# Table differences as 128-row products fed by ScalarE copies, and own rows mixed on TensorE

### What does this kernel compute?

```python
x = x + cross_attention(_layernorm(x), ctx_1024, ...)
x = x + gated_ffn(_layernorm(x), ...)
x = x + _L1_xattn_ref(ctx_1024, _layernorm(x))     # per batch entry: _align_one
x = x + mixture_of_experts(_layernorm(x), ...)

def _align_one(small, large):            # small 77 x 128, large 512 x 128
    D = _pairwise_euclidean(small, large)
    R = _dtw_cost(D)                     # R[i,j] = D[i,j] + min(R[i-1,j], R[i,j-1], R[i-1,j-1])
    i_idx, j_idx, valid = _backtrack(R, T_small, T_large)   # argmin of diagonal, up, left
    contrib = small[i_idx] * valid[:, None]
    return zeros((T_large, d)).at[j_idx].add(contrib)
```

### What was edited?

- The tables WS and MM are now the lower halves of 128-partition tiles WT and MT. After each wave ScalarE copies the entries of one operand of each difference to partitions 64 to 127 (`rows_up`), one copy of two rows and two of one row. A difference is then one product over 128 rows with a matrix of plus and minus ones, and no longer a plus product and a minus product over 64 rows. `steps_between` and `meeting` wait for the copies (`up_ok`), and the copies of the last wave wait for the last `meeting`.
- `meeting` uses 128-row matrices with 64 output rows and no longer 64-row columns with one output row.
- GpSimd makes LESS, MORE, AHEAD, BACK and PICK in place of NEGF.
- The core's own rows are no longer picked out by GpSimd and added by VectorE: TensorE multiplies them by PICK into the bank of the expansion ahead of it, statistics and normalisation read that bank, and ScalarE copies it out.
- The addition of the epsilon ahead of the power moves from GpSimd to VectorE.

```diff
+            step.link(G.tensor_tensor(LESS[:, :], ident[:, 0:HB], ident[:, HB:P], ALU.subtract))
+            step.link(G.tensor_tensor(MORE[:, :], ident[:, HB:P], ident[:, 0:HB], ALU.subtract))
+            for lane, at in ((AHEAD, pf), (BACK, 32 + pf)):
+                step.link(G.memset(lane[:, :], 0.0))
+                step.link(G.tensor_scalar(lane[:, 0:1], ident[:, at:at + 1], -1.0, None, ALU.mult))
...
             def rstd_of(n, t0, t1, done):
 
-                step.link(G.tensor_scalar(std[:, n, t0:t1], mv[:, n, t0:t1, 1], LN_EPS, None, ALU.add))
                 G.tensor_tensor(rstd[:, n, t0:t1], std[:, n, t0:t1], less_half[:, 0:t1 - t0], ALU.pow).then_inc(done, 1)
 
+            for j in range(2):
+                ins = G.tensor_scalar(PICK[:, j, :], ident[:, :], core_c[:, j:j + 1], None, ALU.mult)
+            ins.then_inc(c_pick, 1)
             pool.wait_ge(x1_ok, 1)
             rstd_of(1, 0, half, pow_ok)
...
+            def rows_up(w):
+
+                at, m = w * CB, w % NM * CB
+                if w + 1 < NS:
+                    act.wait_ge(row_ok, w + 1)
+                else:
+                    act.wait_ge(sum_ok, NS)
+                    act.wait_ge(cd_ps, 1)
+                copy(WT[HB:P, 0:RW, at + 1:at + 1 + CB], WS[:, 0:RW, at:at + CB])
+                if w >= NM:
+                    act.wait_ge(along_ok, (w - NM) // 2 + 1)
+                ins = copy(MT[HB:P, 0, m:m + CB], WS[:, 1, at:at + CB])
+                if w + 1 < NS:
+                    act.wait_ge(m1_ok, w + 1)
+                    ins = copy(WT[HB:P, RW, at:at + CB], MM[:, 1, m:m + CB])
+                ins.then_inc(up_ok, 1)
+
             for w in range(NS):
                 if w == 1:
                     act.wait_ge(c_walk, 1)
+                rows_up(w)
                 if w % 2 == 0 and w >= 2:
                     signs(w // 2 - 1)
...
+                pe.wait_ge(up_ok, k + n)
                 if b >= 3:
                     pe.wait_ge(left_ok, b - 1)
-                for c, plus, minus in ((0, lambda r: WS[:, r, at + 1:at + 1 + nw], lambda r: WS[:, r, at:at + nw]),
-                                       (2 * CB, lambda r: WS[:, r + 1, at:at + nw], lambda r: MM[:, r, m:m + nw])):
-                    o = [PS[r * HB:(r + 1) * HB, DF[b], c:c + nw] for r in range(RW)]
-                    for r in range(RW if k + 1 < NS else 1):
-                        mm(o[r], ident[0:HB, 0:HB], plus(r), stop=False, skip_group_check=True)
-                    for r in range(RW if k + 1 < NS else 1):
-                        ins = mm(o[r], NEGF[:, :], minus(r), start=False, skip_group_check=True)
+                rows = range(RW if k + 1 < NS else 1)
+                for r in rows:
+                    mm(PS[r * HB:(r + 1) * HB, DF[b], 0:nw], LESS[:, :], WT[:, r, at + 1:at + 1 + nw], skip_group_check=True)
+                for r in rows:
+                    one, two = (MORE, MT[:, 0, m:m + nw]) if r == 0 else (LESS, WT[:, RW, at:at + nw])
+                    ins = mm(PS[r * HB:(r + 1) * HB, DF[b], 2 * CB:2 * CB + nw], one[:, :], two, skip_group_check=True)
                 ins.then_inc(along_ok, 1)
...
-            stir(7, 2)
+            pe.wait_ge(c_pick, 1)
+            at = [TILE.index(t) for t in range(Q)]
+            for q in range(QO):
+                for j in range(2):
+                    mm(PS[:, 7, q * D:(q + 1) * D], PICK[:, j, :], X[:, at[QO * j + q], :], start=q == 0 and j == 0, stop=False,
+                       skip_group_check=True)
             pe.wait_ge(ld_rows, 32)
             pe.wait_ge(pm_ok, 1)
             for q in range(QO):
-                ins = mm(PS[:, 7, q * D:(q + 1) * D], PM[:, q * P:(q + 1) * P], CKP[:, :])
+                ins = mm(PS[:, 7, q * D:(q + 1) * D], PM[:, q * P:(q + 1) * P], CKP[:, :], start=False, skip_group_check=True)
             ins.then_inc(e_ps, 1)
             stir(2, 7)
```

More of the change, by code:

```diff
@@ L188, in build @@
         DP = PT[0:HB, :, :, :].rearrange("p h c t -> p (h c t)")[:, 3 * SL:3 * SL + RW * W].rearrange("p (r n) -> p r n", r=RW)
-        WS = sb("WS", [HB, RW + 1, 1 + W + CB])
-        MM = sb("MM", [HB, RW, NM * CB])
+        WT = sb("WT", [P, RW + 1, 1 + W + CB])
+        MT = sb("MT", [P, RW, NM * CB])
+        WS, MM = WT[0:HB, :, :], MT[0:HB, :, :]
         US, LS = (sb(n, [P, 2, 2 * CB], F16) for n in ("US", "LS"))
@@ L195, in build @@
         jtmp = WS[0:2, 0, 0:W]
-        NEG, FARI, NEGF = sb("NEG", [P, P], F16), sb("FARI", [P, P], F16), sb("NEGF", [HB, HB])
+        NEG, FARI = sb("NEG", [P, P], F16), sb("FARI", [P, P], F16)
+        LESS, MORE, AHEAD, BACK = (sb(n, [P, HB]) for n in ("LESS", "MORE", "AHEAD", "BACK"))
         SEL = sb("SEL", [P, 4 * NI], F16)
-        T1 = QN
+        PICK = sb("PICK", [P, 2, P])
         FT = sb("FT", [P, NS, RW, NI])
@@ L255, in build @@
         dld = [sem(f"dld{w}") for w in range(len(CUTS) - 1)]
-        c_eps, var_ok, std_ok, kss_ok, kst_ok, qss_ok, qst_ok, pow_ok, pow2_ok, pow3_ok, x3_ok = map(sem, (
-            "c_eps", "var_ok", "std_ok", "kss_ok", "kst_ok", "qss_ok", "qst_ok", "pow_ok", "pow2_ok", "pow3_ok", "x3_ok"))
+        c_pick, c_eps, var_ok, std_ok, kss_ok, kst_ok, qss_ok, qst_ok, pow_ok, pow2_ok, pow3_ok, x3_ok = map(sem, (
+            "c_pick", "c_eps", "var_ok", "std_ok", "kss_ok", "kst_ok", "qss_ok", "qst_ok", "pow_ok", "pow2_ok", "pow3_ok", "x3_ok"))
         rsub_ok, rexp_ok = map(sem, ("rsub_ok", "rexp_ok"))
-        (sum_ok, left_ok, f_ok, fT_ps, fT_sb, ws_ok, v_ps2, along_ok, sign_ok, cd_ps, ci_ok, came_ps,
+        (sum_ok, row_ok, m1_ok, up_ok, left_ok, f_ok, fT_ps, fT_sb, ws_ok, v_ps2, along_ok, sign_ok, cd_ps, ci_ok, came_ps,
          hit_ok, b_ps, bs_ok, bT_ps, pm_ok, e_ps) = map(sem, (
-             "sum_ok", "left_ok", "f_ok", "fT_ps", "fT_sb", "ws_ok", "v_ps2", "along_ok", "sign_ok", "cd_ps", "ci_ok", "came_ps", "hit_ok", "b_ps", "bs_ok", "bT_ps", "pm_ok", "e_ps"))
+             "sum_ok", "row_ok", "m1_ok", "up_ok", "left_ok", "f_ok", "fT_ps", "fT_sb", "ws_ok", "v_ps2", "along_ok", "sign_ok", "cd_ps", "ci_ok", "came_ps", "hit_ok", "b_ps", "bs_ok", "bT_ps", "pm_ok", "e_ps"))
         (on2_ok, oxT_ps, oxT_sb, oxh_ok, oxl_ok, lg_ps, w_lo, w_hi, w_lo2, eg_ps, eu_ps, si_ok, ac_ok, y_ps, y_ok, st_out) = map(
@@ L426, in _ @@
             step.link(G.tensor_scalar(FARI[:, :], ident[:, :], FAR, None, ALU.mult))
-            step.link(G.tensor_scalar(NEGF[:, :], ident[0:HB, 0:HB], -1.0, None, ALU.mult))
+            step.link(G.tensor_tensor(LESS[:, :], ident[:, 0:HB], ident[:, HB:P], ALU.subtract))
[3 more added lines that the diff above has]
+                step.link(G.tensor_scalar(lane[:, 0:1], ident[:, at:at + 1], -1.0, None, ALU.mult))
             for n, c in enumerate((0, HB, 32, HB + 32)):
@@ L460, in _ @@
             rstd_of(2, half, Q, pow2_ok)
[L462 to L469, removed]
             pool.wait_ge(x3_ok, 1)
@@ L651, in _ @@
             nc.scalar.activation(warm[:, 0:1], warm[:, 1:2], ACT.Silu)
+            act.wait_ge(on2_ok, QO)
+            copy(XO[:, :, :].rearrange("p q d -> p (q d)"), PS[:, 7, 0:QO * D]).then_inc(xo_ok, 1)
             act.wait_ge(oxT_ps, 1)
@@ L674, in stats @@
                     ins = V.bn_aggr(mv[:, n, t, :], bst[:, n, t, :])
+                if n:
+                    step.link(ins)
+                    ins = V.tensor_scalar(std[:, n, t0:t1], mv[:, n, t0:t1, 1], LN_EPS, None, ALU.add)
                 ins.then_inc(done, 1)
@@ L900, in wave @@
                 for r in range(RW if k + 1 < NS else 1):
-                    step.mark(V.tensor_tensor(m[:, r, :], WS[:, r, at:at + CB], WS[:, r, at + 1:at + 1 + CB], ALU.min))
-                    step.wait()
+                    ins = V.tensor_tensor(m[:, r, :], WS[:, r, at:at + CB], WS[:, r, at + 1:at + 1 + CB], ALU.min)
+                    if r == 0:
+                        step.link(ins)
+                    else:
+                        ins.then_inc(m1_ok, 1)
+                        dve.wait_ge(m1_ok, k + 1)
                     if k == OUTER:
@@ L908, in wave @@
                     if r < RW - 1 and k + 1 < NS:
-                        step.mark(ins)
+                        ins.then_inc(row_ok, 1)
                         if k % 2 == 0 and k >= 4:
                             last_left((k - 4) // 2)
-                        step.wait()
+                        dve.wait_ge(row_ok, k + 1)
                 ins.then_inc(sum_ok, 1)
@@ L958, in _ @@
             dve.wait_ge(e_ps, 1)
[L959 to L962, removed]
+            mixed = PS[:, 7, 0:QO * D].rearrange("p (q d) -> p q d", d=D)
+            stats(mixed, 3, 0, QO, x3_ok)
             dve.wait_ge(x3_ok, 1)
@@ L965, in _ @@
             for t in range(QO):
-                normalise(XNO[:, t, :], XO[:, t, :], 3, t).then_inc(on2_ok, 1)
+                normalise(XNO[:, t, :], mixed[:, t, :], 3, t).then_inc(on2_ok, 1)
             dve.wait_ge(oxh_ok, 1)
@@ L1019, in add_out @@
                 dve.wait_ge(y_ps, e + 1)
+                if not e:
```

(9 more changed lines are left out.)

### What does the profiler show before the change?

One profiled execution on the slowest core, in us unless ns is written; L12 is line 12 of the kernel. 1 busy time (PEld: TensorE's weight loads), 2 busy tenths in 40 slices (PEclk: granted clock), 3 DMA queues, 4 the chain that ended last, 5 costly groups with the idle time before them and its releaser, 6 DMA issues.

```text
span 164.1 us, 2839 instructions; the slowest of 8 cores (161.2 to 164.1 us)
## 1 busy us (share of the span) xinstructions
PE 132.2 (81%) x1002; PEld 100.3 (61%) x1007; DVE 102.2 (62%) x417; ACT 46.2 (28%) x103; POOL 40.6 (25%) x100
## 2 busy tenths in 40 slices
PE   6997999998678599399999999993333349899992
PEld 1665779997567277176567677662221224789992
DVE  1566996036653648989898988355444453696552
ACT  3235535556309244111222111153000000331220
POOL 6960998896424200000000000015000002000000
PEclk9999999999999959855555555555555555999999
DMA  7799780000000000160000000000000000000001
GB/s 115 197 329 308 216 173 4 0 4 0 0 0 2 14 15 14 30 150 2 0 0 4 0 0 6 0 0 0 0 0 0 0 0 0 6 0 0 4 0 32
DMA packets 2246, 6.67 MB, mean 41 GB/s; under 512 B 334, under 2 KB 1464, under 8 KB 1976
## 3 DMA queue, kind: packets, MB, share of 16 engines
q1 hardware_dynamic: 2047, 6.18, 13.8%
q10 hardware_dynamic: 185, 0.31, 1.3%
HBM read 5.28 MB, written 1.21 MB: 40 GB/s over the span
## 4 chain that ended last, share of the span: by engine, by line
PE 59%; DVE 23%; issue 5%; DMA 5%; ACT 3%; POOL 2%; POOLq 0%; DVEq 0%; ACTq 0%; SPq 0%
PE PS L1036 55%; DVE hit L932 7%; DVE WS L906 3%; DMA cost_skewed<-PT 3%; DVE MM L901 2%; DMA PT<-cost_skewed 2%; DVE bst L671 2%; PE PS L1150 1%; POOL rstd L447 1%; ACT Q L479 1%; DVE X L790 1%; DVE mv L674 1%; PE PS L1073 1%; DVE XN L678 1%; DVE Q L743 1%
## 5 line engine op out<-in xcount | busy, mean ns | idle before, releaser
L1036 PE MATMUL PS<-WS,ident 64*64 64x128 f32 (+1 forms) x108 | 17.1, 404 | 3.4 <-DVE WS L906 2.8
L1036 PE MATMUL PS<-hs,blk 128*128 128x1 f16 x39 | 7.3, 187 | 14.2 <-DVE hit L932 14.2
L1036 PE MATMUL PS<-idle 128*128 128x512 bf16 (+1 forms) x41 | 16.7, 497 | 1.9 <-POOL idle L340 1.5
L932 DVE SCALAR_TENSOR_TENSOR hit<-JH,PS,FT 128x16 f32<-128x16 f32 x39 | 10.1, 259 | 12.0 <-PE PS L1036 12.0
L906 DVE TENSOR_TENSOR_SCAN WS<-MM,WS,PT 64x64 f32<-64x64 f32 x43 | 14.8, 343 | 1.5
L636 ACT ACTIVATE US<-PS,tiny 128x128 f16<-128x128 f32 (+1 forms) x14 | 5.1, 364 | 37.3 <-PE PS L1036 37.3
L1036 PEld LDWEIGHTS PS<-hs,blk 128*128 128x128 f16 x39 | 4.1, 105 | 17.4 <-DVE hit L932 17.4
L465 POOL TENSOR_SCALAR XO<-X,AR 128x128 f32<-128x128 f32 x2 | 1.2, 605 | 54.6 <-DVE FX L882 54.6
L1036 PEld LDWEIGHTS PS<-WS,ident 64*64 64x64 f32 x108 | 9.6, 201 | 5.4 <-DVE WS L906 4.2
L901 DVE TENSOR_TENSOR MM<-WS 64x64 f32<-64x64 f32 x53 | 11.3, 212 | 1.5
L479 ACT ACTIVATE XNT<-PS 128x256 f32<-128x256 f32 x5 | 1.9, 383 | 35.3 <-PE PS L1428 28.2
(11 more groups left out here) (256 smaller groups left out, 306.5 us busy)
## 6 DMA issues: line engine op xcount, KB each, us to landing
MW<-in_moe_dram SPq DMA_DIRECT2D x1, 2048.0 KB, 13.4
MW<-in_moe_dram SPq DMA_DIRECT2D x1, 1028.0 KB, 16.0
cost_skewed<-W13L SPq DMA_DIRECT2D x2, 448.0 KB, 4.8
wi<-in_ffn_dram SPq DMA_DIRECT2D x1, 576.0 KB, 7.3
PT<-cost_skewed SPq DMA_DIRECT2D x1, 416.0 KB, 5.0
AR<-in_rest_dram SPq DMA_DIRECT2D x1, 258.0 KB, 5.3
X<-in_x_dram SPq DMA_DIRECT2D x2, 128.0 KB, 2.8
AF<-in_first_dram ACTq DMA_DIRECT2D x1, 243.5 KB, 5.0
```

The lines of the kernel that those rows point to most:

```text
L932: V.scalar_tensor_tensor(hit[:, :, :], JH[:, :, :], came, bc(FT[:, i // RW:i // RW + NB, i % RW, i // RW].unsqueeze(2), [P, NB, 2]), ALU.i ...
L1036: return nc.tensor.matmul(o, l, r, start=start, stop=stop, **kw)
```

### How long did it take before?

| what | value |
| --- | --- |
| median of 3 runs | 165.85 us (165.68 to 165.87) |
| the profiled execution: its time, its span on core 0 | 165.85 us, 164.1 us |
| TensorE, VectorE, ScalarE, GpSimd busy | 81%, 62%, 28%, 25% of the span |
| attention and FFN, to the start of the table | 0 to about 60 us |
| last minimum and scan of the table end | 103.75 us |
| walk back along the path | 111.3 to 132.8 us |
| expansion and layernorm | 133.3 to 140 us |
| experts | 140 to 161.6 us |
| granted TensorE clock, 68.3 to 133.3 us / 140 to 161.5 us | 0.50 / 1.00 |

### Faster or slower?

Run time stayed within half a per cent, up by 0.34%.

The changed kernel takes 166.34 us (median of 6 runs, 166.25 to 166.43) against 165.83 us (median of 6, 165.45 to 165.93): a ratio of 1.0034, 95% interval 1.0021 to 1.0047. It is slower by 0.5 us. The profiled execution has a span of 164.6 us on core 0.

A forecast was written before the change was run, and what follows sets the result against it. VectorE was taken to set the pace through most of the table, TensorE at the meeting products. 1.5 + 0.6 - 1.7 - 0.45 gave about -0.1 us, plus 0.3 us gain for the clock: 165.4 us, range 164.0 to 166.9.

The forecast's parts named there:

- The late power: Second layernorm: GpSimd's PICK and other matrices come in front, so the power starts about 1.5 us late, on the chain.
- The first waves: Table's start: six ScalarE row copies make the signs about 0.7 us late, the first loaded-table wave 0.6 us late.
- The end of the table: Meeting products: half as many, side by side, let TensorE keep up; 1.7 us gained at the start of the walk back.
- The strongest way to the other side: 128-row products don't run side by side, so the table's end gains only 0.7 us: about 166.7 us; no separate chance given.
- The expansion and its layernorm: VectorE's 0.43 us addition goes, epsilon saves about 0.15 us, own rows' products cost about 0.3 us; 0.45 us with the other layernorm.
- The epsilon: Epsilon's addition on VectorE: saves about 0.15 us at each of two layernorms.
- The clock in the table: Fuller use of the array might raise the granted clock from 0.50 in the table; weighed as 0.3 us on average.
- the gains foreseen at 2.15 us: 1.7 us at the start of the walk back and 0.45 us at the expansion and the other layernorm.
- the losses foreseen at 2.1 us: 1.5 us for the late power and 0.6 us for the late first wave from the loaded table.

### Why was the prediction wrong?

**The main cause.** The change gives GpSimd new constants to make, 2.6 us of them net (1.85 us for the four small matrices where the one before took 0.43 us, and 1.2 us for the two that pick the core's own rows). The last 1.2 us stand right ahead of the wait for the second layernorm's variances, where GpSimd had 0.4 us to spare. With those constants moved into later gaps and all else kept, the kernel took 163.02 us, which is 3.3 us below the change as made (166.34) and 2.8 us, or 1.8%, below the kernel before. On the slowest cores 2.75 us of the 3.3 us is the delay and the clock's fall behind it; the other 0.5 us is a clock that fell elsewhere on one of them. GpSimd work of the same length put into the kernel before took it from 165.80 to 170.32 us. So the sum of the change is a loss by the place of a few constants, while its idea is a gain of 2.8 us.

**The late power** of the second layernorm was foreseen, at 1.5 us. The delay measured is 1.7 us (1.17 to 2.86 us), as the small matrices took 1.4 us net and not about 1 us. The step that failed is "the power starts about 1.5 us late, and the chain runs through it": it priced the delay as a shift and stopped there, with nothing for TensorE's clock. TensorE, which had waited 0.33 us for the normalised rows, now waits 2 us, and on four of eight cores its granted clock fell to 1.2 GHz behind that wait (0.50 from 43.5 to 46.6 us on core 0). Its products, 0.12 us apart on the cores that kept the clock, came 0.22 us apart, which cost three cores, the slowest among them, 0.9 us and the fourth 0.3 us. So the term of 1.5 us was 2.6 us on the slowest core. Idle products put into the wait kept the clock at 1.00 on all cores and brought the time to 165.41 us, with the delay still there. The Trainium skill, page "TensorE: Matmul & The Clock Gate", section "What's actually happening", states that the array's clock is throttled by default and that activity releases it; the trace agrees as far as it goes: a stir in the wait held 2.4 GHz, and without it some cores fell and others, with the same idle time, did not.

**The first waves** of the table were foreseen 0.6 us late: six row copies by ScalarE ahead of the first signs, the signs 0.7 us late by them. The first wave of the loaded table is 0.8 us late on an undisturbed core (13.61 to 14.44 us behind the last statistics), but the way there was another. The signs are 1.65 us late (8.82 to 10.47 us) and VectorE's weight subtraction 1.6 us, and 0.7 us of that is hidden, because the wave behind it used to wait 0.66 us for the table's transfer. The forecast had read the slack ahead of the signs, 1.48 us, on core 0, where the granted clock had stood at 0.50 from 58 to 60 us; on core 4 it was 0.18 us. That 0.6 us came near is luck. On the slowest core another 0.5 us went to the clock, which fell as TensorE's wait for the copies ended (0.66 from 67 to 68 us, then 0.50). With the first copies ahead of the weight copies the stretch was still 14.24 us, as the copies of a third wave and the weights stayed ahead of the first signs.

**The end of the table** was foreseen as a gain of 1.7 us at the start of the walk back. It was 2.0 us (7.55 to 5.54 us), and 0.5 us more within the waves, of which a wait of VectorE for the codes explains 0.2 us and gaps without a releaser the rest. The two halves' 128-row products do run side by side: a pair's differences, sixteen instructions that took about 1.8 us before (from 69.60 us), are eight in 0.9 us now (73.91 to 74.79 us), at the same clock of 0.50. That is 0.11 us for each, where the whole-array products of the own rows take 0.21 us each at that clock (eight in 1.71 us). The strongest way to the other side, that they would not run side by side, was not what happened.

**The walk back** was not in the sum at all. GpSimd's old mix of the own rows ran beside its first steps and slowed them; without it the walk takes 20.80 us, not 21.51. With that mix put back, unused, it was 21.50 us again and the time rose to 167.01. That is a gain of 0.7 us that could have been read from the trace before, where one step took 0.76 us and not 0.24 us.

**The expansion and its layernorm** gained 0.46 us, where 0.43 us for the addition and 0.15 us for the epsilon, less 0.3 us for the own rows' products, were counted, and 0.15 us for the epsilon at the other layernorm: right in size, but not term by term. The addition's place gave the 0.46 us by itself. The own rows' products outlast VectorE's work by about 0.1 us, and VectorE's wait behind them is 1.38 us as before. The epsilon's 0.13 us at this layernorm went to the normalisation, which reads the bank now and takes 0.73 us and not 0.60 us.

**The epsilon** was counted as a saving of 0.15 us at each of two layernorms. At the second layernorm it saves 0.1 us (1.17 to 1.05 us with the constants out of the way). But in two stretches that the sum didn't name it costs 0.24 us each (3.83 to 4.07 and 6.6 to 6.82 us), since VectorE now does it ahead of its next work on the other half, where GpSimd had done it aside. With the epsilon back on GpSimd both stretches were as before.

**The clock in the table** stayed at 0.50 from 68 to 100 us on nearly every core (0.50 to 0.52); the 0.3 us weighed in for its rise were not there.

Added up over the stretches, the gains foreseen at 2.15 us were about 3.7 us, and the losses foreseen at 2.1 us were about 3.0 us without the clock and 4.4 us with it on the slowest core. Both sides were counted too low, and that they nearly cancelled, so that the time missed by only 0.9 us, is luck.

### What carries over to other kernels?

A queue with 0.4 us of slack ahead of a step on the path has no room for set-up work: put constants where the profile shows idle time in brackets behind the last step that they could delay, and look for their slot as carefully as for the work they serve. When a delay makes TensorE wait, price the clock as well as the wait, and on all cores, as the slowest sets the time. Read a slack on several cores too: the one that the forecast read was 1.48 us on the core that it looked at and 0.18 us on another. An engine's work that is itself off the path can still be on it through another engine that reads memory beside it.

### What did the runs show of the hardware that was not expected?

- The same 2 us of idle time were followed by a fall of TensorE's clock to 0.50 on cores 0, 4, 5 and 6 and not on cores 1, 2, 3 and 7, in one execution of one program. Behind 2.6 us of it (2.57 to 2.67 us, with the constants' work added to the kernel before) the clock fell on all eight. Eight idle bf16 products of 512 columns in the 2 us gap kept it up on all.
- A VectorE instruction of 0.24 us took 0.75 us beside a GpSimd sum of 0.72 us that began at the same time, and 0.38 and 0.29 us beside its products with a scalar, which took 0.60 us each.
- Two products of 128 rows and 64 output columns into the two output halves run side by side, as those of 64 rows did: four of them took 0.9 us at a clock of 0.50, and four whole-array ones 1.7 us.
- Gaps of 0.2 us with no releaser stand in VectorE's waves in the kernel before (one) and in the one with late constants and the epsilon back on GpSimd (two), and not in the changed kernel, at VectorE code that does the same work in all. What sets them stays open.
